# Context keys stored once per bf16 part and repeated on load; operand rows stored slot by slot

### What does this kernel compute?

```python
B, S, D, SC, H, HD, NL = 4, 256, 128, 1601, 16, 8, 6
for i in range(NL):
    xn = adaln(x, cond, n1_w[i], n1_b[i])
    q, k, v = split(xn @ qkv_w[i].T)
    x = x + attn(rope(q), rope(k), v, src_mask) @ so_w[i].T
    xn = adaln(x, cond, n2_w[i], n2_b[i])
    q = rope(xn @ cq_w[i].T)
    k = rope(context @ ck_w[i].T)          # 4 x 1601 keys
    v = context @ cv_w[i].T
    x = x + attn(q, k, v, ctx_mask) @ co_w[i].T
    x = x + gelu(adaln(x, cond, n3_w[i], n3_b[i]) @ f1_w[i].T + f1_b[i]) @ f2_w[i].T + f2_b[i]

def attn(q, k, v, mask):
    scores = einsum('bqhd,bkhd->bhqk', q, k) / sqrt(HD)
    return einsum('bhqk,bkhd->bqhd', softmax(where(mask, -inf, scores)), v)
```

### What was edited?

The context keys are stored once per part, in a tensor of 32 rows a head (high, middle, low, bias), and a unit of the long attention loads them with three loads for each pair of heads where it had one: rows 0 to 31, rows 0 to 15 again, rows 0 to 7 again. Queries and self-attention keys keep seven slots of rows, now in the order slot by slot within a head, and each slot is a store of its own. The part pairs are the same, in another order.

```diff
@@ -29,10 +29,12 @@
 MASKED = -1.0e30 / 8
 
 
-PARTS_Q = (0, 0, 0, 1, 2, 1)
-PARTS_K = (1, 2, 0, 0, 0, 1)
-SLOTS = len(PARTS_Q) + 1
-BIAS = SLOTS - 1
+BIAS = 3
+PARTS_Q = (0, 0, 0, None, 1, 1, 2)
+PARTS_K = (0, 1, 2, None, 0, 1, 0)
+PARTS_ONCE = (0, 1, 2)
+SLOTS = len(PARTS_Q)
+REPEATS = ((0, 4, 0), (0, 2, 4), (0, 1, 6))
 ROWS = HD * SLOTS
 R0 = 1
 VW = 32
@@ -81,6 +83,11 @@
         return (self.r + k) % n
 
 
+def slot_rows(s):
+
+    return slice(s * HD, (s + 1) * HD)
+
+
 def wait(eng, sem, value):
 
     if isinstance(value, int) and value <= 0:
@@ -107,10 +114,10 @@
     psum = top.enter_context(nc.psum_tensor("psum", [P, 8, 512], F32))
 
 
-    k_ctx_d = nc.dram_tensor("k_ctx_parts", [P, SLOTS, B, SC], BF16, kind="Internal").ap()
-    k_self_d = nc.dram_tensor("k_self_parts", [P, SLOTS, NTOK], BF16, kind="Internal").ap()
-    k_first_d = nc.dram_tensor("k_first_parts", [P, SLOTS, NTOK], BF16, kind="Internal").ap()
-    q_d = nc.dram_tensor("q_parts", [P, SLOTS, NTOK], BF16, kind="Internal").ap()
+    k_ctx_d = nc.dram_tensor("k_ctx_parts", [H, (BIAS + 1) * HD, B, SC], BF16, kind="Internal").ap()
+    k_self_d = nc.dram_tensor("k_self_parts", [H, SLOTS * HD, NTOK], BF16, kind="Internal").ap()
+    k_first_d = nc.dram_tensor("k_first_parts", [H, SLOTS * HD, NTOK], BF16, kind="Internal").ap()
+    q_d = nc.dram_tensor("q_parts", [H, SLOTS * HD, NTOK], BF16, kind="Internal").ap()
 
     x_sb = sb(top, "x_sb", [P, TILES, D])
     z_sb = sb(top, "z_sb", [P, TILES, D])
...
@@ -935,6 +942,10 @@
         late = min(NV, 5)
         at = [v * 2 * NJ // (NV - late) for v in range(NV - late)] + [2 * NJ + 4 * v // late for v in range(late)]
         v_after = [[v for v in range(NV) if at[v] == i] for i in range(steps)]
+        def written(j):
+
+            return sum(16 for i in range(j % JB, min(j, NJ), JB) for part in jobs[i]["parts"] if part is not None)
+
         with nc.Block() as block:
             @block.tensor
             def _(pe):
@@ -994,7 +1005,7 @@
                     n = jobs[j]["n"]
                     pool.wait_ge(mid_done, j + 1)
 
-                    wait(pool, parts_out[j % JB], 16 * 3 * (j // JB))
+                    wait(pool, parts_out[j % JB], written(j))
                     pool.tensor_tensor(lo[:, j % JB, 0:n], rest[:, j % JB, 0:n], mid[:, j % JB, 0:n], ALU.subtract).then_inc(lo_done, 1)
 
                 for j, job in enumerate(jobs):
@@ -1027,7 +1038,7 @@
                     n = jobs[j]["n"]
                     act.wait_ge(total_made, j + 1)
 
-                    wait(act, parts_out[j % JB], 16 * 3 * (j // JB))
+                    wait(act, parts_out[j % JB], written(j))
                     act.activation(hi[:, j % JB, 0:n], tot[:, j % JB, 0:n], ACT.Copy).then_inc(hi_done, 1)
 
 
@@ -1046,13 +1057,12 @@
                 for j, job in enumerate(jobs):
                     n = job["n"]
                     for part, done in enumerate((hi_done, mid_done, lo_done)):
-                        slots = [s for s in range(BIAS) if job["parts"][s] == part]
-                        step = slots[1] - slots[0] if len(slots) > 1 else 1
-                        src = parts[part][:, j % JB, 0:n].unsqueeze(1).to_broadcast([P, len(slots), n])
                         sp.wait_ge(done, j + 1)
-                        sp.dma_start(job["dst"](slice(slots[0], slots[-1] + 1, step)), src).then_inc(parts_out[j % JB], 16)
+                        for s in range(len(job["parts"])):
+                            if job["parts"][s] == part:
+                                sp.dma_start(job["dst"](s), parts[part][:, j % JB, 0:n]).then_inc(parts_out[j % JB], 16)
                 for r in range(JB):
-                    wait(sp, parts_out[r], 16 * 3 * len(range(r, NJ, JB)))
+                    wait(sp, parts_out[r], written(NJ + (r - NJ) % JB))
         clear()
 
 
@@ -1129,9 +1139,10 @@
                 else:
                     eng.wait_ge(exp_done, n + 1)
 
-        k_units = k_dram.rearrange("(h d) s b n -> h (d s) b n" if long else "(h d) s (b n) -> h (d s) b n", h=H, b=B)
-        q_units = q_d.rearrange("(h d) s (b n) -> h (d s) b n", h=H, b=B)
-        LOADS = 5
+        k_units = k_dram if long else k_dram.rearrange("h r (b n) -> h r b n", b=B)
+        q_units = q_d.rearrange("h r (b n) -> h r b n", b=B)
+        repeats = REPEATS if long else ((0, SLOTS, 0),)
+        LOADS = 2 * len(repeats) + 3
 
         with nc.Block() as block:
             @block.sync
@@ -1144,7 +1155,9 @@
                     for hh in range(2):
                         rows = slice(64 * hh + R0, 64 * hh + R0 + ROWS)
                         heads = slice(4 * quad + hh, 4 * quad + hh + 3, 2)
-                        sp.dma_start(kst[rows, r, :, :], k_units[heads, :, b, :].rearrange("j r n -> r j n")).then_inc(loads, 16)
+                        for frm, n, to in repeats:
+                            own = slice(64 * hh + R0 + to * HD, 64 * hh + R0 + (to + n) * HD)
+                            sp.dma_start(kst[own, r, :, :], k_units[heads, frm * HD:(frm + n) * HD, b, :].rearrange("j r n -> r j n")).then_inc(loads, 16)
                         sp.dma_start(qst[rows, r, :, :], q_units[heads, :, b, :].rearrange("j r n -> r j n")).then_inc(loads, 16)
                     sp.dma_start(qst[0:65:64, r, :, :].rearrange("p j n -> p (j n)"), zeros[0:65:64, :]).then_inc(loads, 16)
 
...
@@ -1671,8 +1684,8 @@
             jobs, vjobs = [], []
             for c in range(NTOK // 512):
                 cols = slice(c * 512, (c + 1) * 512)
-                jobs.append(rope_job("q", xnT[:, cols], 512, None, PARTS_Q, lambda slots, cols=cols: q_d[:, slots, cols]))
-                jobs.append(rope_job("k", xnT[:, cols], 512, None, PARTS_K, lambda slots, cols=cols: k_self_d[:, slots, cols]))
+                jobs.append(rope_job("q", xnT[:, cols], 512, None, PARTS_Q, lambda s, cols=cols: q_d[:, slot_rows(s), cols]))
+                jobs.append(rope_job("k", xnT[:, cols], 512, None, PARTS_K, lambda s, cols=cols: k_self_d[:, slot_rows(s), cols]))
             for b in range(B):
                 vjobs.append((xnT, w("v"), [(b * S + t * P, P) for t in range(KTS_SELF)], v_self[:, b, :, :, 0:HD], None))
             make_operands(jobs, vjobs, par)
@@ -1683,11 +1696,11 @@
             cuts = [0, 401, 801, 1201, SC]
             for c in range(NTOK // 512):
                 cols = slice(c * 512, (c + 1) * 512)
-                jobs.append(rope_job("cq", xnT[:, cols], 512, None, PARTS_Q, lambda slots, cols=cols: q_d[:, slots, cols]))
+                jobs.append(rope_job("cq", xnT[:, cols], 512, None, PARTS_Q, lambda s, cols=cols: q_d[:, slot_rows(s), cols]))
             for b in range(B):
                 for lo_, hi_ in zip(cuts, cuts[1:]):
-                    jobs.append(rope_job("ck", ctxT[:, b * SC + lo_:b * SC + hi_], hi_ - lo_, lo_, PARTS_K,
-                                         lambda slots, b=b, keys=slice(lo_, hi_): k_ctx_d[:, slots, b, keys]))
+                    jobs.append(rope_job("ck", ctxT[:, b * SC + lo_:b * SC + hi_], hi_ - lo_, lo_, PARTS_ONCE,
+                                         lambda s, b=b, keys=slice(lo_, hi_): k_ctx_d[:, slot_rows(s), b, keys]))
                 tiles = key_tiles(SC)
                 for lo_, hi_ in ((0, 4), (4, 8), (8, 12), (12, 13)):
                     vjobs.append((ctxT, w("cv"), [(b * SC + k, n) for k, n in tiles[lo_:hi_]],
```

More of the change, by code:

```diff
@@ L406, in _ @@
                     sp.wait_ge(bias_rows_made, 3)
-                    sp.dma_start(k_self_d[:, BIAS, :], mbs[:, 0, :]).then_inc(stored, 16)
-                    sp.dma_start(k_first_d[:, BIAS, :], mbs[:, 1, :]).then_inc(stored, 16)
-                    sp.dma_start(q_d[:, BIAS, :], mbs[:, 2, :]).then_inc(stored, 16)
+                    sp.dma_start(k_self_d[:, slot_rows(BIAS), :], mbs[:, 0, :]).then_inc(stored, 16)
+                    sp.dma_start(k_first_d[:, slot_rows(BIAS), :], mbs[:, 1, :]).then_inc(stored, 16)
+                    sp.dma_start(q_d[:, slot_rows(BIAS), :], mbs[:, 2, :]).then_inc(stored, 16)
                     sp.wait_ge(stored, 48)
@@ L551, in _ @@
                     sp.wait_ge(bias_rows_made, b + 1)
-                    sp.dma_start(k_ctx_d[:, BIAS, b, :], mb[:, b % 2, :]).then_inc(stored, 16)
+                    sp.dma_start(k_ctx_d[:, slot_rows(BIAS), b, :], mb[:, b % 2, :]).then_inc(stored, 16)
                 sp.wait_ge(stored, 16 * B)
@@ L1630, in build_program @@
                 jobs.append(dict(n=512, w=wqkv[:, w * D:(w + 1) * D], ws=None, bias=bq[:, w:w + 1], rhs=xnT[:, cols], parts=parts,
-                                 dst=lambda slots, w=w, cols=cols: (k_first_d if w else q_d)[:, slots, cols]))
+                                 dst=lambda s, w=w, cols=cols: (k_first_d if w else q_d)[:, slot_rows(s), cols]))
         for b in range(B):
```

### What did one profiled run look like?

One profiled execution on the slowest core, in us unless ns is written; L12 is line 12 of the kernel. 1 busy time (PEld: TensorE's weight loads), 2 busy tenths in 40 slices (PEclk: granted clock), 3 DMA queues, 4 the chain that ended last, 5 costly groups with the idle time before them and its releaser, 6 DMA issues. The chain is left out here.

```text
span 4822.9 us, 87128 instructions
## 1 busy us (share of the span) xinstructions
PE 3719.6 (77%) x33692; PEld 1735.0 (36%) x33692; DVE 3076.4 (64%) x6261; ACT 2596.0 (54%) x3527; POOL 747.3 (15%) x736
## 2 busy tenths in 40 slices
PE   5999999958676886578765886758866788658879
PEld 2555555525432233322322223322233223232236
DVE  4666666651357974489555993569745895559931
ACT  3555555443244774367552773547734576527743
POOL 2433333410121001300013001110013000130000
PEclk9999999967787997889977997779978899779989
DMA  1000000012123212412114221242123221242201
GB/s 51 5 10 13 1 5 1 1 60 76 59 67 84 44 29 72 112 39 44 30 58 116 50 43 49 57 97 46 33 71 97 49 50 25 63 116 43 50 20 31
DMA packets 238821, 237.14 MB, mean 49 GB/s; under 512 B 23438, under 2 KB 209482, under 8 KB 237258
## 3 DMA queue, kind: packets, MB, share of 16 engines
q1 hardware_dynamic: 238410, 231.48, 19.5%
HBM read 137.55 MB, written 93.43 MB: 48 GB/s over the span
## 5 line engine op out<-in xcount | busy, mean ns | idle before, releaser
L1258 ACT ACTIVATE probs<-psum 128x1024 f32<-128x1024 f32 x1472 | 1468.7, 1024 | 547.9 <-PE psum L1194 537.5
L1273 DVE TENSOR_REDUCE mp<-psum 128x1 f32<-128x400 f32 (+1 forms) x3072 | 1602.8, 570 | 185.8 <-PE psum L1164 158.2
L1164 PE MATMUL psum<-kst,qst 57*128 57x400 bf16 (+1 forms) x3072 | 548.7, 352 | 376.3 <-DVE mp L1273 298.1
L1207 PE MATMUL psum<-probs,v_ctx 128*9 128x256 f32 (+1 forms) x9984 | 762.5, 385 | 1.5 <-ACT probs L1258 1.5
L1194 PE MATMUL psum<-qst,kst 57*128 57x256 bf16 (+1 forms) x5888 | 603.2, 285 | 54.4 <-ACT probs L1258 42.1
L798 DVE TENSOR_REDUCE mp<-psum 128x2 f32<-128x928 f32 (+1 forms) x256 | 287.5, 1123 | 303.9 <-PE psum L617 303.3
L311 POOL TENSOR_SCALAR rstd<-mv 128x2 f32<-128x2 f32 x84 | 18.8, 224 | 2927.9 <-DVE mv L337 2927.5
L1194 PEld LDWEIGHTS psum<-qst,kst 57*128 57x128 bf16 (+1 forms) x5888 | 181.8, 97 | 663.6 <-issue 417.7
L1242 ACT ACTIVATE qst<-psum 1x512 bf16<-1x512 f32 x416 | 241.4, 580 | 298.5 <-PE psum L1180 293.5
L1286 DVE TENSOR_REDUCE nm<-psum 128x2 bf16<-128x512 f32 x448 | 290.2, 693 | 169.9 <-PE psum L1171 167.3
L1164 PEld LDWEIGHTS psum<-kst,qst 57*128 57x128 bf16 x3072 | 153.3, 94 | 601.2 <-DVE mp L1273 463.2
(11 more groups left out here) (199 smaller groups left out, 4727.8 us busy)
## 6 DMA issues: line engine op xcount, KB each, us to landing
kst<-k_ctx_parts SPq DMA_DIRECT2D x192, 350.2 KB
qst<-q_parts SPq DMA_DIRECT2D x416, 56.0 KB
k_ctx_parts<-hi_layers SPq DMA_DIRECT2D x72, 300.0 KB, 4.5
k_ctx_parts<-mid_layers SPq DMA_DIRECT2D x72, 200.0 KB, 3.8
kst<-k_self_parts SPq DMA_DIRECT2D x192, 56.0 KB
q_parts<-hi_layers SPq DMA_DIRECT2D x24, 384.0 KB, 2.6
l_moe_w<-in_L_w SPq DMA_DIRECT2D x32, 256.0 KB, 2.7
W<-in_layers SPq DMA_DIRECT2D x7, 1155.0 KB
```

Source lines behind the costliest of these rows:

```text
L1164: mm = pe.matmul(psum[:, bank(n + hh), 0:cut[c + 1] - cut[c]], qst[rows, r, j, qt * P:(qt + 1) * P], kst[rows, r, j, cut[c]:cut[c + 1]], s ...
L1207: mm = pe.matmul(psum[VW * c:VW * c + VC, AB, 0:S], v[0:n, b, t, 4 * quad + c, :], probs[0:n, m % NP, (2 * hh + j) * S:(2 * hh + j + 1) * ...
L1258: act.activation(probs[0:n, s % NP, :], psum[0:n, slot(("step", s)):slot(("step", s)) + 2, :].rearrange("p a n -> p (a n)"), ACT.Exp, scal ...
L1273: dve.tensor_reduce(mp[:, u % 2, 2 * j + qt, hh, c:c + 1], psum[:, bank(n + hh), 0:cut[c + 1] - cut[c]], op=ALU.max, axis=AX.X).then_inc(m ...
```

### What were the times without the change?

| what | value |
|---|---|
| time, median of 3 | 4791.17 us (4786.59 to 4791.57) |
| profiled execution, its own time | 4824.81 us |
| its span in the profile | 4822.9 us |
| busy, share of the span | TensorE 77%, VectorE 64%, ScalarE 54%, GpSimd 15% |
| mean DMA rate, all queues | 49 GB/s |
| layer 1, context operands, 1423 to 1474 us: busy | TensorE 29.81, VectorE 22.20, ScalarE 19.85, GpSimd 30.31 us |
| the same stretch: DMA share, rate, granted clock | 0.81, 204 GB/s, 0.87 |
| layer 1, long attention, 1494 to 1820 us: DMA share, rate | 0.18, 38 GB/s |
| layer 1, self operands: 12 stores issued | from 1288.58 to 1299.81 us |

### What happened to the run time?

The edit cost 0.82% of the run time.

The changed kernel took 4830.44 us (median of 4, 4827.27 to 4833.01) beside 4791.37 us (4786.59 to 4795.58) for the kernel before: a ratio of 1.0082, interval [1.0064, 1.0099]. 4762 us had been forecast.

The account below looks back on a forecast made before the run. Context operands bound by a store round trip: 7.5 us a layer gained, less 1.5 (self stores), 0.8 (loads) and 0.3 (query jobs), near 5; 30 us over six layers, less 1.5 for the first attention: 4762 us, range 4738 to 4784.

Parts of the forecast that it names:

- The round trip of the context operands: Context operand stage: two jobs' cycle falls from 6.0 to about 4.8 us, 2.4 us a job, gaining 7.5 us a layer.
- the query jobs: A deduction of 0.3 us a layer from the gain, for the query jobs.
- The added stores: Query and self-attention key rows: six stores a job for three, about 0.4 us of queue each; last issue moves some 1.5 us.
- The loads of the long attention: First unit of the long attention: four more loads, 1.7 us of issue, partly hidden before landing, so 0.8 us a layer.
- The strongest way to the other side: Context landing stays 3.5 us, added issues (5 us a self stage, 4 us context) come through: 4840 us; chance of slower 0.07.

### Why was the prediction wrong?

**The main cause.** The changed kernel was forecast at 4762 us and took 4830. The gain of the context part is real and of about the forecast size, and the slot by slot stores of the self operands take it back. With these stores alone added to the kernel before it went from 4832 to 4867 us, 35 more; with them alone undone in the changed kernel the time was 4791.6 us against 4832.2 for the kernel before, 41 less. Together they gave 4831.7 beside 4834.3 us. Over the six layers and the first attention, forecast and then measured (means of three traces of each kernel): context operands 43 us less and 53 less, self and first operands 10.5 more and 32.6 more, self-attention nothing and 14.9 more, long attention 4.8 more and 10.9 more.

**The round trip of the context operands: right.** The prediction took the stage as bound by the part buffers waiting for their stores, saw the low part's store land in 2.3 us instead of 3.6, and the cycle at 2.4 us a job. Measured are 2.2 us and 4.9 / 2 = 2.45 us. It counted 7.5 us a layer, 0.3 us less for the query jobs; the stage fell from 58.0 to 51.6 us in the first pair of traces (6.4) and by 8.9 us a layer against the later ones, where the old store landed in 3.9 to 4.1 us. (0.4 x 16 is 6.4 and not 6.5 us, which changes nothing.) The Trainium skill says in "DMA: Bandwidth & Descriptors", section "Latency and other measured facts", that the fixed cost of a DMA shrinks under lighter memory load; the fall of the landing of the same 100 KB from 3.6 to 2.2 us fits that, with the DMA engines busy for 0.51 of that stage in layer 1 where it was 0.81, though the shorter queue ahead of the store is in that figure too.

**The added stores: the step that failed.** They were priced at about 0.4 us of the queue each, as were the old stores, which go into rows of one stride, and only the last issue of the self operands was to move, by 1.5 us. Each took 0.60 us, and the last issue moved by 5.6 us in layer 1 (17.8 us after the first in place of 12.2). A slot is now 16 heads of 8 rows, a destination in two levels; six stores a job into the old one-stride rows took 0.45 us each and landed in 1.8 us, against 0.60 and 2.4 us. Four jobs of six stores at 0.64 us from start to start are 15.4 us of queue in a stage in which the parts were made and issued in 12, so the issuer became the limit, and the self operands went from 15.9 to 20.6 us a layer. That is 28 us over six layers and 4.6 us in the first attention, where 10.5 us had been allowed for both together.

**The self-attention after it: a term that was missing.** It took 14.9 us more over six layers with the same instructions (means of three traces of each kernel), mostly at a lower granted clock. In these windows (from 6 us after its first load to 14 us before the next stage's first store) the columns are the stretch, its length, busy time of TensorE, its weight loads, VectorE, ScalarE and GpSimd, then the granted clock, DMA share and GB/s. The kernel before in one of these traces, layers 2 to 4:

```profile
1877.00:1962.70 85.70, 59.59 (x630) 28.01 (x630) 50.49 (x112) 55.88 (x84) 1.96 (x4) 0.86 0.13 38
2443.80:2529.40 85.60, 59.58 (x630) 28.07 (x630) 50.66 (x112) 55.93 (x84) 1.96 (x4) 0.86 0.14 39
3008.60:3096.00 87.40, 62.59 (x628) 30.30 (x629) 50.63 (x111) 55.98 (x84) 1.92 (x4) 0.81 0.13 38
```

The changed kernel:

```profile
1882.00:1968.30 86.30, 60.00 (x630) 28.00 (x630) 50.55 (x111) 55.89 (x84) 1.97 (x4) 0.86 0.14 39
2446.90:2537.70 90.80, 65.39 (x630) 30.82 (x630) 51.51 (x115) 56.13 (x84) 2.15 (x5) 0.78 0.13 37
3015.30:3107.60 92.30, 67.33 (x630) 31.43 (x630) 51.34 (x116) 56.11 (x84) 2.18 (x6) 0.75 0.13 36
```

The kernel before falls as low, but less often. Its first trace, layer 1:

```profile
1310.10:1401.70 91.60, 66.79 (x630) 31.21 (x630) 51.15 (x115) 56.19 (x84) 2.08 (x5) 0.76 0.13 36
```

Of the 24 such stretches in four traces of the kernel before, three are below 0.80; of the 18 in three traces of the changed kernel, eleven. These are means of the full 2.4 GHz level and the 1.2 GHz level. It goes with the slot by slot stores. The granted clock over whole executions averages 0.888 to 0.889 in each group of executions of the kernels that have them (40 in all), and 0.891 to 0.895 in each group of those without (93). The self-attention took 644.5 us with the stores undone and 656.9 and 661.0 us in the two kernels that had only them; the changed kernel's traces have 652.7 to 657.9 and those of the kernel before 636.8 to 650.5. What lowers the clock stays open. TensorE stood idle longer before this stage, 14.6 us up to its first matmul in layer 1 for 10.3, but the length of the gap does not order the times: with six stores a job into the old one-stride rows it was 11.3 us, and that is the kernel with 661.0 (one trace).

**The loads of the long attention: mis-sized.** The four extra loads of the first unit were put at 1.7 us of issue, of which half was to be hidden behind the landing, 0.8 us a layer. None was hidden. In layer 1 of the kernel before the unit's loads begin at

```profile
1473.73 0.35 SPq L1147 DMA_DIRECT2D kst<-k_ctx_parts  x1
```

and the first matmul starts at 1480.62 us, 6.9 us later; in the changed kernel they begin at 1473.31 and it starts at 1481.70 us, 8.4 us later. In both it starts 4.67 us after the last issue of the unit ends, so the 1.5 us of added issue come through whole. Over all layers of three traces of each kernel the means are 6.9 and 8.4 us as well. TensorE's own wait grew by less (13.05 to 13.95 us). The long attention as a whole took 1.8 us a layer more, 10.9 in all, and 2.4 us a layer in the kernel that had the three loads without the slot by slot self stores; what is beyond the 1.5 us was not followed. (The unit's loads are 812 KB, two of 350.2 and two of 56.0 KB, and not 750; the forecast does not rest on it.)

**The strongest way to the other side, stated as 4840 us** (its 5 and 4 us a layer come to 4845), had the store's landing stay at 3.5 us. It did not, 2.2 us was measured; its other half, that the added issues all come through, is what happened: 4.7 us a layer in the self operands, forecast there as 5.

**What stays open.** The first comparison had the changed kernel 0.8% slower, since the kernel before took 4791 us there; beside it twice later the two were equal within 0.2%. The stores explain why the gain of 41 us is gone, not why the kernel before was once 41 us quicker. Of that first occasion there is one trace of the kernel before, of an execution of 4824.81 us. Its context operands are 16 us shorter than later (348.1 for 364.4) and its self-attention 11 us longer (650.5 for 639.6). So a quicker context operand stage may be a part of the 41 us; the rest no trace shows.

### What carries over to other kernels?

Price a DMA issue by a row with the same shape of destination, not by its bytes: a store of 128 KB to 128 rows at one stride cost 0.45 us of issue right behind another and 0.34 us after a pause, one to 16 groups of 8 rows 0.60 us. Before splitting one store into several, add up issue times against the time in which the stage makes its data; where the issues are already back to back at the stage's end, every added one is on the path. When a change has a gaining and a losing part, run each alone: here a kernel with the gaining part and without the changed stores of the self operands was 41 us faster than the kernel before by the medians.

### What did the runs show of the hardware?

A VectorE subtraction with two inputs in SBUF and a GpSimd operation held each other up where they met. In the context operands of the changed kernel the VectorE subtraction for the rest (two float32 inputs) began to fall on the GpSimd sum of the next job. Timeline, first a subtraction that met no such sum, then one that did:

```profile
1449.15 0.58 DVE L984 TENSOR_TENSOR rest_layers<-tot_layers,hi_layers 128x401 f32<-128x401 f32 x1 [1.51 <-ACT hi_layers L1042]
...
1449.61 0.94 POOL L1009 TENSOR_TENSOR lo_layers<-rest_layers,mid_layers 128x400 bf16<-128x400 f32 x1 [0.88 <-ACT mid_layers L1029]
...
1458.02 1.03 POOL L1018 TENSOR_TENSOR tot_layers<-mixA_layers,mixB_layers 128x400 f32<-128x400 f32 x1 [0.23 <-DVE mixB_layers L997]
1458.11 1.38 DVE L984 TENSOR_TENSOR rest_layers<-tot_layers,hi_layers 128x401 f32<-128x401 f32 x1 [0.17 <-ACT hi_layers L1042]
...
1459.01 1.28 POOL L1009 TENSOR_TENSOR lo_layers<-rest_layers,mid_layers 128x400 bf16<-128x400 f32 x1
...
1459.41 0.56 DVE L995 TENSOR_TENSOR mixA_layers<-psum,cos 128x400 f32<-128x400 f32 x1
```

The sum had started 0.09 us before the subtraction and kept its 1.03 us; the subtraction took 1.38 us for 0.58, and the GpSimd subtraction for the low part, which began before the other had ended, 1.28 for 0.94. The VectorE product at 1459.41, with one input in PSUM, kept 0.56 us beside the same GpSimd operation. Over the whole kernel 35 of the 132 subtractions for the rest took over 0.9 us before and 94 after, and their mean went from 770 to 1085 ns. The Trainium skill, "SBUF — State Buffer", section "SBUF: two separate sides", says that a VectorE operation with two SBUF inputs and a GpSimd operation that reads SBUF share one pair of ports and lock each other out; the trace agrees: the operation that came first kept its time and the next one was longer. It goes with the context part of the change: with the self-operand stores undone 98 of the 132 were over 0.9 us, and with those stores alone added to the kernel before 30. What this costs the stage was not isolated.

The same 128 KB store took 1.8 us from issue to landing into rows of one stride and 2.4 us into 16 groups of 8 rows, at equal bytes and on the same queue.
